# Two groups per transfer in the first node stage of a graph network, with a sums ring of 12 and loads 10 groups ahead

### What is the reference?

```python
agg = jax.ops.segment_sum(tp, src, num_segments=N) / DENOM      # tp: messages of the edges
agg_s = agg[:, :96]
agg_v = agg[:, 96:].reshape(N, 128, 3)
out_s = agg_s @ W_out_s + skip_s                                # skip: linear in x
out_v = jnp.einsum('nmi,mk->nki', agg_v, W_out_v) + skip_v
fs = jax.nn.silu(out_s[:, :MUL0])
gate = jax.nn.sigmoid(out_s[:, MUL0:MUL0 + 32])
gv = gate[:, :, None] * out_v
gnn = jnp.concatenate([fs, gv.reshape(N, -1)], axis=-1)
...
x = _layernorm(x + gnn(x, ...), axis=-1)                        # 100000 x 160, float32
x = _layernorm(x + gnn2(x, ...), axis=-1)                       # the second layer
```

### What was edited?

In the first node stage one transfer now moves two neighbouring groups: a partition holds eight consecutive nodes in place of two times four, for x, for the sums and for the store alike, and the semaphore of the even slot stands for both. Loads run 10 groups ahead in place of 8. The ring of sums has 12 slots in place of 8; x keeps 16. The store of a pair is issued in the turn of the even group four back, after the loads of that turn. The second node stage keeps its transfers of one group; only the counts that its waits start from change. The diff, cut to what bears on this:

```diff
-        AHEAD = (8, 14)
+        AHEAD = (10, 14)
...
+        def signal(L, sems, t):
+
+            return sems[t.slot(RING) - t.slot(RING) % 2 if L.k == 0 else t.slot(RING)]
...
-            L.agg_slots = RING // 2 if k == 0 else RING
+            L.agg_slots = 12 if k == 0 else RING
...
+        def two_groups(dram, t):
+            return dram[0:NODES, :].rearrange("(g p j) w -> g p (j w)", p=P, j=2 * J)[t.n // 2]
+
         def load_x(sp, L, t):
 
             b = t.slot(RING)
-            sp.dma_start(L.x[b].rearrange("p j w -> p (j w)"), group(L.x_dram, t, ROW)).then_inc(L.x_loaded[b], 16)
+            if L.k == 1:
+                sp.dma_start(L.x[b].rearrange("p j w -> p (j w)"), group(L.x_dram, t, ROW)).then_inc(L.x_loaded[b], 16)
+            elif b % 2 == 0:
+                sp.dma_start(node_x[:, b:b + 2, :, :].rearrange("p b j w -> p (b j w)"), two_groups(L.x_dram, t)).then_inc(L.x_loaded[b], 16)
...
-        def sync_nodes(sp, L):
-            lead = AHEAD[L.k]
+        def sync_nodes0(sp, L):
+            lead = AHEAD[0]
 
             def turn(s):
                 t = s.plus(lead)
-                if t.exists:
+                if t.exists and t.n % 2 == 0:
                     b, a = t.slot(RING), t.slot(L.agg_slots)
                     if t.back(RING):
-                        if L.k == 0:
-                            sp.wait_ge(L.stored[b], 16 * served(L, t.plus(-RING)))
-                        else:
-                            sp.wait_ge(L.y_ready, t.n - RING + 1)
+                        sp.wait_ge(L.stored[b], 16 * t.round)
                     if t.back(lead):
                         load_x(sp, L, t)
-                    if L.k == 0 and t.back(L.agg_slots):
-                        sp.wait_ge(L.t_ready, t.n - L.agg_slots + 1)
-                        sp.wait_ge(L.o_done, t.n - L.agg_slots + 1)
-                    sp.dma_start(L.agg_flat[a], group(L.sums, t, L.sums_w)).then_inc(L.sums_loaded[b], 16)
+                    if t.back(L.agg_slots):
+                        sp.wait_ge(L.t_ready, t.n - L.agg_slots + 2)
+                        sp.wait_ge(L.o_done, t.n - L.agg_slots + 2)
+                    sums = node_sums[:, a * J * OUT0:(a + 2) * J * OUT0]
+                    sp.dma_start(sums, two_groups(L.sums, t)).then_inc(L.sums_loaded[b], 16)
+                t = s.plus(-4)
+                if t.exists and t.n % 2 == 0:
+                    b = t.slot(RING)
+                    sp.wait_ge(L.norm_ready, t.n + 2)
+                    sp.wait_ge(L.last_normed, t.n + 2)
+                    sp.dma_start(two_groups(L.out_dram, t), node_x[:, b:b + 2, :, :].rearrange("p b j w -> p (b j w)")).then_inc(L.stored[b], 16)
+
+            run_turns(sp, GROUPS, RING, lead, 4, turn)
...
-                    pe.wait_ge(L.x_loaded[b16], 16 * served(L, t))
+                    pe.wait_ge(signal(L, L.x_loaded, t), 16 * served(L, t))
```

More of the change, by code:

```diff
@@ L285, in build_gnn @@
         x_loaded, sums_loaded, node_stored = ring("x_loaded", RING), ring("sums_loaded", RING), ring("node_stored", RING)
-        AHEAD = (8, 14)
+        AHEAD = (10, 14)
         def served(L, t):
-            earlier_layer = len(range(t.slot(RING), GROUPS, RING)) if L.k == 1 else 0
+            earlier_layer = len(range(t.slot(RING), GROUPS, RING)) if L.k == 1 and t.slot(RING) % 2 == 0 else 0
             return t.round + 1 + earlier_layer
+        def signal(L, sems, t):
+            return sems[t.slot(RING) - t.slot(RING) % 2 if L.k == 0 else t.slot(RING)]
         def node_layer(k):
@@ L386, in load_x_ahead, with turn, sync_nodes1 @@
                 load_x(sp, L, Turn(0, n, RING, GROUPS))
-        def sync_nodes(sp, L):
-            lead = AHEAD[L.k]
+        def sync_nodes0(sp, L):
+            lead = AHEAD[0]
+            def turn(s):
+                t = s.plus(lead)
+                if t.exists and t.n % 2 == 0:
+                    b, a = t.slot(RING), t.slot(L.agg_slots)
+                    if t.back(RING):
+                        sp.wait_ge(L.stored[b], 16 * t.round)
+                    if t.back(lead):
+                        load_x(sp, L, t)
+                    if t.back(L.agg_slots):
[10 more added lines that the diff above has]
+            run_turns(sp, GROUPS, RING, lead, 4, turn)
+        def sync_nodes1(sp, L):
+            lead = AHEAD[1]
             def turn(s):
@@ L393, in turn @@
                 if t.exists:
-                    b, a = t.slot(RING), t.slot(L.agg_slots)
+                    b = t.slot(RING)
                     if t.back(RING):
-                        if L.k == 0:
-                            sp.wait_ge(L.stored[b], 16 * served(L, t.plus(-RING)))
-                        else:
-                            sp.wait_ge(L.y_ready, t.n - RING + 1)
+                        sp.wait_ge(L.y_ready, t.n - RING + 1)
                     if t.back(lead):
                         load_x(sp, L, t)
-                    if L.k == 0 and t.back(L.agg_slots):
-                        sp.wait_ge(L.t_ready, t.n - L.agg_slots + 1)
-                        sp.wait_ge(L.o_done, t.n - L.agg_slots + 1)
-                    sp.dma_start(L.agg_flat[a], group(L.sums, t, L.sums_w)).then_inc(L.sums_loaded[b], 16)
+                    sp.dma_start(L.agg_flat[b], group(L.sums, t, L.sums_w)).then_inc(L.sums_loaded[b], 16)
                 t = s.plus(-3)
                 if t.exists:
-                    b = t.slot(RING)
                     sp.wait_ge(L.norm_ready, t.n + 1)
[L410 to L413, removed]
+                    y = node_y[t.slot(Y_RING)][:, :, :]
+                    sp.dma_start(group(L.out_dram, t, L.out_w), y.rearrange("p j w -> p (j w)")).then_inc(L.stored[t.slot(RING)], 16)
             run_turns(sp, GROUPS, RING, lead, 3, turn)
         def wait_stored(engine, L):
-            for b in range(RING):
-                engine.wait_ge(L.stored[b], 16 * (L.k + 1) * len(range(b, GROUPS, RING)))
+            for b in range(0, RING, 2 if L.k == 0 else 1):
+                pairs = len(range(b, GROUPS, RING)) if b % 2 == 0 else 0
+                engine.wait_ge(L.stored[b], 16 * (pairs if L.k == 0 else pairs + len(range(b, GROUPS, RING))))
         @block.sync
@@ L437, in _ @@
             sp.wait_ge(layers[0].scattered, 64 * QUADS)
-            sync_nodes(sp, nodes[0])
+            sync_nodes0(sp, nodes[0])
             sync_edges(sp, layers[1])
@@ L444, in _ @@
             sp.wait_ge(layers[1].scattered, 64 * QUADS)
-            sync_nodes(sp, nodes[1])
+            sync_nodes1(sp, nodes[1])
             wait_stored(sp, nodes[1])
@@ L510, in turn @@
                     b, b16 = t.slot(Y_RING), t.slot(RING)
-                    wait_apart(pool, L.x_loaded[b16], 16 * served(L, t))
+                    wait_apart(pool, signal(L, L.x_loaded, t), 16 * (t.round + 1))
                     pool.wait_ge(L.silu_ready, t.n + 1)
@@ L747, in turn @@
                     if L.k == 0:
-                        wait_apart(pe, L.sums_loaded[t.slot(RING)], 16 * served(L, t))
+                        wait_apart(pe, signal(L, L.sums_loaded, t), 16 * served(L, t))
                     if t.back(2):
@@ L1057, in turn @@
                     b, a = t.slot(2), t.slot(L.agg_slots)
-                    dve.wait_ge(L.sums_loaded[t.slot(RING)], 16 * served(L, t))
+                    dve.wait_ge(signal(L, L.sums_loaded, t), 16 * (t.round + 1))
                     dve.wait_ge(L.o_done, t.n + 1)
```

### Where does the old version spend its time?

The page is one execution under the profiler, slowest core; times in us unless marked ns, Lnnn a source line. Parts: engine busy times, 40 slices in busy tenths (PEclk is TensorE's granted clock), DMA queues, the critical chain, the costliest instruction groups (busy, mean ns, idle before and its releaser), DMA issues. The chain is left out here.

```text
span 2750.9 us, 59960 instructions
## 1 busy us (share of the span) xinstructions
PE 2372.9 (86%) x17836; PEld 2253.6 (82%) x17836; DVE 2132.7 (78%) x9263; ACT 1712.2 (62%) x3891; POOL 2198.2 (80%) x2335
## 2 busy tenths in 40 slices
PE   5889999866656999999996898888884999999997
PEld 5889999865546999999996888788884888888886
DVE  5767888644325999999996766666763999999998
ACT  3444555322224999999994444444442899999998
POOL 7842667777666999999996888888885889888987
PEclk9999999988777999999998999999997999999999
DMA  9997898976987999999983445444446899999994
GB/s 360 411 413 248 179 208 204 202 157 131 257 171 214 350 350 349 350 350 351 350 301 93 76 72 77 73 72 76 73 68 181 284 317 318 313 321 318 318 317 170
DMA packets 324849, 649.40 MB, mean 236 GB/s; under 512 B 41264, under 2 KB 146736, under 8 KB 316336
## 3 DMA queue, kind: packets, MB, share of 16 engines
q1 hardware_dynamic: 248144, 576.92, 61.7%
q0 software_dynamic: 75264, 67.79, 17.2%
q10 hardware_dynamic: 1120, 0.88, 0.1%
HBM read 338.00 MB, written 307.42 MB: 235 GB/s over the span
## 5 line engine op out<-in xcount | busy, mean ns | idle before, releaser
L479 POOL DMA_INDIRECT sums<-arena,sidx x392 | 636.0, 1623 | 294.3 <-issue 181.1
L757 PE MATMUL wide<-w_skip_s,same 128*128 128x96 f32 (+1 forms) x3136 | 590.5, 270 | 81.7 <-DVE arena L1111 81.4
L758 PE MATMUL wide<-w_skip_v,same 128*128 128x96 f32 x3136 | 629.6, 283 | 0.0
L877 ACT ACTIVATE arena<-arena,node_shift,node_rstd 128x160 f32<-128x160 f32 x1372 | 603.3, 509 | 14.2 <-POOL node_shift L614 9.0
L757 PEld LDWEIGHTS wide<-w_skip_s,same 128*128 128x128 f32 x3136 | 486.9, 192 | 121.5 <-issue 121.1
L758 PEld LDWEIGHTS wide<-w_skip_v,same 128*128 128x128 f32 x3136 | 478.3, 193 | 0.0
L499 POOL TENSOR_TENSOR node_rstd<-node_varp,minus_half 128x4 f32<-128x4 f32 x392 | 398.7, 1017 | 80.7 <-ACT node_varp L844 49.6
L793 ACT ACTIVATE wx<-wide 128x896 f32<-128x896 f32 (+1 forms) x196 | 164.4, 839 | 394.4 <-PE wide L658 394.4
L862 ACT ACTIVATE same<-wide 128x1024 f32<-128x1024 f32 x392 | 394.1, 1006 | 16.7 <-PE wide L740 16.7
L1024 DVE BATCH_NORM_STATS2 node_stats<-arena 128x6 f32<-128x160 f32 x1568 | 389.1, 307 | 0.1
L739 PE MATMUL wide<-ident,arena 128*128 128x128 f32 x1568 | 366.6, 274 | 10.8 <-DMA arena<-in_x_rows 9.9
(11 more groups left out here) (112 smaller groups left out, 5300.9 us busy)
## 6 DMA issues: line engine op xcount, KB each, us to landing
sums<-zeros SPq DMA_DIRECT2D x32, 2376.0 KB
arena<-sums SPq DMA_DIRECT2D x196, 384.0 KB, 5.7
sums<-zeros SPq DMA_DIRECT2D x132, 483.0 KB
arena<-in_x_rows SPq DMA_DIRECT2D x196, 322.0 KB, 5.3
x_rows<-arena SPq DMA_DIRECT2D x196, 322.0 KB, 4.5
arena<-x_rows SPq DMA_DIRECT2D x196, 322.0 KB, 4.5
arena<-sums SPq DMA_DIRECT2D x196, 322.0 KB, 4.9
out_rows<-arena SPq DMA_DIRECT2D x196, 320.0 KB, 3.6
```

The lines of the kernel that those rows point to most:

```text
L479: gp.indirect_dma_start(L.sums, bass.IndirectOffsetOnAxis(ap=L.sidx[:, 4 * q + tile:4 * q + tile + 1], axis=0), L.acc[q % ACC_SLOTS][:, po ...
L757: mm(o[:, j, 0:so], xT[:, j * P:(j + 1) * P], ws[:, 0:so], start=not summed, stop=not summed)
L758: last = mm(o[:, j, so:so + V3], xT[:, (J + j) * P:(J + j + 1) * P], wv[:, :], start=not summed, stop=not summed or j % 2 == 1)
L877: last = f(res[:, j, :], y[:, j, :], ACT.Identity, bias=node_shift[b][:, j:j + 1], scale=node_rstd[b][:, j:j + 1])
```

### What were the times without the change?

| what | value |
| --- | --- |
| median of 3 runs | 2752.32 us |
| profiled execution: its own time, and its span | 2753.19 us, 2750.9 us |
| first load of sums, nodes 0 | issued at 847.94 us |
| last stores of nodes 0 | issued from 1427.01 us on, for 12.70 us |
| busy over the whole span: PE, DVE, ACT, POOL | 86%, 78%, 62%, 80% |
| load of sums: size, median us to landing | 384 KB, 5.7 us |
| load of x: size, median us to landing | 322 KB, 5.3 us |
| store of x: size, median us to landing | 322 KB, 4.5 us |
| highest DMA rates in the first 20 us of the stage | mostly 390 to 420 GB/s, often 418 |
| SyncE's longest wait, 900 to 1400 us | for GpSimd's L519, 260.1 us in 165 times |

### What was expected?

VectorE's dense turn was taken to bound the kernel before, a closed store-load loop of 7.6 us against 6.05 us the one after. 90 x 1.55 us = 140 us, less some 15 us, gave +125 us: 2877 us, range 2800 to 2945.

### What happened to the run time?

Slower: a run takes 9.5% more time than it did.

The kernel after takes 3013.61 us (median of 6 runs, 3007.26 to 3016.93), the one before in the same session 2751.44 us. The ratio is 1.0947, with a 95% interval of 1.0933 to 1.0961: 262 us slower. The forecast was slower, 2877 us, with a range up to 2945 us, so the direction held and the size lies outside the range.

What follows compares the result with a forecast made beforehand.

Steps and rivals of the forecast that it cites:

- The main cause: First node stage, SyncE's queue: loads wait for the store issued last, a closed loop of 7.6 us against the allowed 6.05 us.
- The step that set the pace before: First node stage before: VectorE's dense turn sets the pace, 3.03 us a group, DMA close behind at 351 GB/s.
- The part of the loop that does not depend on size: Closed loop of SyncE's queue: about 1.9 us fixed, from a 384 KB load landing in 3.0 us, 1.1 us its bytes.
- the load, called lone: A 384 KB load that landed in 3.0 us, 1.1 us of it bytes at 351 GB/s; source of the fixed 1.9 us.
- The store that landed in 2.4 us: An unqueued single store, taken to show that even the best case is no trifle beside 6.05 us.
- The step that failed: Loop's bytes: loads 1.45 MB in 4.1 us, store 0.66 MB in 1.9 us at 351 GB/s; sum with fixed part 7.9 us.
- the leaning: Loop's length: taken as 7.6 us, between 7.9 us at 351 GB/s and 7.1 us at 418 GB/s.
- the 15 us that were allowed for compute catching up: End of first node stage: some 15 us off 140 us, as compute finishes right behind the last load.
- the forecast's 1.55 us for a pair: First node stage: loss per pair load waiting for a store; 90 x 1.55 us = 140 us.
- transfers of two groups are slow in themselves: First node stage, a follow-up's rival: pair period stays near 8 to 9 us, kernel above 2930 us; no chance given.
- the lead of 10 or the ring of 12 costs by itself: First node stage, a follow-up's rival: lead or ring costs the time, kernel above 2900 us without pairs; no chance given.
- What pairs are worth with the loop open: First node stage, strongest other side: loop hides under VectorE, only start and end differ, 2750 us; within 0.2%: 0.10.

### Why the direction was right and the size was not

**The main cause, rightly named.** The change makes a closed loop in SyncE's program: issue a store, wait until that same store has landed, issue the two loads, issue the next store behind them. A load ten groups ahead reuses the x slot of the group six back, and that pair's store is the one issued last. A round of this loop takes 9.12 us, where a pair needs 6.05 us, and 88 steps of 3.07 us, less some 15 us caught up at the end of the stage, make up the loss of 262 us but for some 7. The number that shows the cause: with every size, ring and lead of the change kept and only the store issued ahead of the loads in each turn, the kernel took 2755.66 us in place of 3013.61 us. With the store left where it was and loads 8 groups ahead in place of 10, it took 2754.89 us. In both traces the wait for a store is gone, and a pair is back at 6.05 us. The trace of the changed kernel has that wait 77 times between 900 and 1600 us, 590 us in sum.

**The step that set the pace before, right as far as the runs go.** VectorE without a gap, at 3.03 us for a group, was said to set the pace, with the DMA close behind. The two kernels with pairs and an open loop keep that pace at about 350 GB/s, and SyncE waits there for compute and not for transfers. TensorE is busy all the time there too, and no run tells which of the two engines sets the pace.

**The part of the loop that does not depend on size, about right and partly by luck.** It was put at 1.9 us, from a load of 384 KB that landed in 3.0 us, less its bytes at 351 GB/s. A loop of single groups (1.053 MB, 5.53 us) and a loop of pairs (2.105 MB, 9.12 us) give 1.94 us. But the load, called lone, was the first of eight issued within 4.05 us, and at the loop's 293 GB/s the same reading leaves 1.7 us. The store that landed in 2.4 us leaves 1.5 us at 351 GB/s; it was called unqueued, though the store issued 3.0 us earlier took 4.7 us to land. The Trainium skill, page "DMA: Bandwidth & Descriptors", section "Anatomy of one DMA — SWDGE (gpsimd) path", states for one transfer issued from GpSimd a fixed cost of about 2.0 us, most of it the confirmation that the last byte was written. The fitted 1.94 us is close to it, here for three transfers issued together from SyncE; what it consists of no run here shows. The section's rule adds the bytes at 436 GB/s, and by it this loop would take 2.0 + 2.105 / 0.436 = 6.8 us, an estimate; the measured 9.12 us decides against that rate for this loop.

**The step that failed: the rate at which the loop's bytes pass.** The prediction let the pair of loads take 4.1 us and the store 1.9 us, at the 351 GB/s of the stage before, and then leaned to the 418 GB/s of the stage's first 20 us, which brought 7.9 us down to 7.6 us. Measured are 9.12 us, which less 1.94 us leaves 7.18 us for 2.105 MB, 293 GB/s. With the load of sums cut to a quarter the loop took 7.17 us, which again fits about 300 GB/s. The 351 GB/s came from a stretch in which the DMA engines had a busy share of 1.00, and the loop empties its own queue on each round. The 418 GB/s was no mean at all but the rate of slices of half a microsecond. Over the 20 us that they lie in, from 846 us on in the kernel before, the mean is 274 GB/s (289 from 850 to 870 us); the closed loop has such slices too, here with its mean over 16.2 us (40 slices in each row, GB/s):

```profile
GB/s 2 72 123 0 0 37 178 350 375 418 270 209 227 190 264 356 412 393 418 418 418 412 445 393 393 374 408 417 357 171 123 210 335 372 405 124 48 92 326 423
DMA packets 2173, 5.48 MB, mean 274 GB/s; under 512 B 235, under 2 KB 363, under 8 KB 2171
```

```profile
GB/s 38 0 20 0 153 89 305 267 382 424 284 255 288 258 197 152 372 416 414 427 331 153 51 0 0 0 204 114 280 293 407 373 337 288 228 288 152 288 340 396
DMA packets 759, 3.75 MB, mean 232 GB/s; under 512 B 81, under 2 KB 81, under 8 KB 757
```

Without the leaning the same sum gives 2752 + 90 x 1.85 - 15 = 2904 us, still some 110 us short. The upper end of the range, 2945 us, stands by the same sum for a round of 8.4 us, or 326 GB/s. The rest of the sum was sound: 88 steps of 9.12 - 6.05 = 3.07 us are 270 us, less the 15 us that were allowed for compute catching up, is 255 us, which is what the stage grew by. With the forecast's 1.55 us for a pair it came to 125 us. The 15 us show in the traces: from the issue of the last load of x to the first gather of the next stage it is 26.4 us (from 1686.5 us) in the changed kernel and 41.8 us (from 1420.6 us) in the one with loads 8 ahead.

**The rivals.** That transfers of two groups are slow in themselves is excluded by the two open kernels with pairs, at 2755 and 2756 us. That the lead of 10 or the ring of 12 costs by itself is excluded by the kernel with those two alone, 2746.36 us (ratio 0.9992, 0.9977 to 1.0007). That pairs are needed for the loss is excluded too: single groups loaded 12 ahead, so that the slot's store is again the last one issued, took 3181.21 us. TensorE's granted clock between 1100 and 1200 us did fall, from 1.00 of full speed (2.4 GHz) to 0.90 in the mean, so part of that time was granted at the lower level, 1.2 GHz. TensorE was busy for 77 of these 100 us in place of 100, as it waited for loads of x. The clock does not explain the loop: SyncE's stores waited for compute for 2.3 us in all from 900 to 1600 us.

**What pairs are worth with the loop open.** Little, and on the wrong side: ratios 1.0019 (1.0004 to 1.0033) and 1.0020 (1.0006 to 1.0034), some 5 us. From the first load of sums to the first gather of the next stage these take 612.8 and 612.5 us against 611.9 us, so the traces place under 1 us of it in this stage; where the rest lies stays open. The change takes issues off SyncE's queue, and that queue had slack: in the kernel before, SyncE waited for GpSimd's rows for 260 of the 500 us from 900 to 1400 us.

### What carries over to other kernels?

When a ring's slot is loaded again, count how many issues lie between the store that frees it and the wait for that store. If it is the store issued last, the queue empties on every round. The period was then some 2 us plus the bytes of the round at about 300 GB/s here, and it costs time once it is longer than compute's. A longer lead of the loads in a ring of 16 did this (single groups, 12 ahead: 3181.21 us), and so did coarser turns (pairs, 10 ahead: 3013.61 us). One turn of pairs less of lead undid it, and so did the store ahead of the loads. Size such a loop from a trace in which the queue does run empty, not with the rate of a stretch in which it never does, and not with the highest rates of short slices.

### What did the runs show of the hardware that was not expected?

The same bytes kept the DMA engines busy for longer when the queue emptied on each round. In the open stage with pairs the busy share was 0.97 over 6.05 us, 5.9 us for a pair. In the closed one it was 0.75 over 9.12 us, 6.8 us. So of the 3.07 us lost on each pair about 0.9 us is engine time for the same bytes, and the rest is idle. Over the whole program it shows in the page's third part, first the kernel with loads 8 ahead, then the changed one:

```profile
q1 hardware_dynamic: 205808, 576.90, 60.9%
```

```profile
q1 hardware_dynamic: 205808, 576.90, 58.9%
```

The last column is a share of the span: 0.609 x 2755.9 = 1678 us against 0.589 x 3004.8 = 1770 us, for equal packets and bytes. Single groups show it too: with loads 12 ahead the column is 56.0% of 3179.2 us, 1780 us, against 61.7% of 2750.9 us, 1697 us, in the kernel before, for the same 248,144 packets. What makes a packet take longer there was not tried.
